# A Mamba block with a ReLU FFN and eight SwiGLU experts: second softplus kept in PSUM, decays ahead of table loads, weight casts in the front, new engine orders

### What is the reference?

```python
# layer 1: x + mamba(ln1(x)), then h = ln2(x), x + relu(h w1 + b1) w2 + b2
xi, z = split(ln1(x) @ in_proj_w.T, 2)
xc = silu(depthwise_conv(xi, 4 taps) + conv_b)
dt, B, C = split(xc @ x_proj_w.T, [8, 24])
dt = softplus(dt @ dt_proj_w.T + dt_proj_b)
dA = exp(dt[..., None] * A);  dBx = dt[..., None] * B * xc[..., None]   # 16 states
h = dA_t * h + dBx_t;  y_t = sum_n h * C_t                # over 256 steps
y = (y + D * xc) * silu(z);  return y @ out_proj_w.T
# layer 2, after a layernorm of (input + layer 1):
for wg, wu, wd in 8 experts (128 -> 512 -> 128):  acc += (silu(x @ wg) * (x @ wu)) @ wd
return layernorm(x + acc)
```

### What does the change do?

Softplus of chunk 1 is written back into its PSUM bank; VectorE makes `u` from that bank, and ScalarE copies it to SBUF as `dt` after that. Decays 11 and 12 of chunk 0 are made ahead of the two table loads around that softplus; 13 and 14 follow them, then the copy. The high parts of experts 0 and 1 are cast by VectorE in the front instead of by ScalarE, GpSimd splits expert 0 there, and expert 0's weights are loaded ahead of two small ones. TensorE runs 23 warming matmuls at its start instead of 29. All five order tables are new (cut here).

```diff
--- before.py
+++ after.py
...
-PE_AT = {"c 2": -39.3, "conv 1": -39.2, "c 3": -38.4, "z 1": -38, "x_proj 1": -37.2, "c 4": -37, "dt_proj 1": -34.1,
...
+PE_AT = {"c 2": -38.6, "conv 1": -38.5, "c 3": -37.55, "z 1": -37.2, "x_proj 1": -36.55, "c 4": -34.55,
+         "dt_proj 1": -33.85, "c 5": -33.55, "c 6": -29.2, "c 7": -28.85, "c 8": -24.2, "c 9": -7.2, "c 10": -6.6,
...
-DVE_AT = {"split_bc 1": -36.1, "dt_x 1": -33.7, "scan 0": -7.7, "scan 1": -7.05, "read 0": -7, "read 1": -6.999,
...
+DVE_AT = {"split_bc 1": -36.2, "dt_x 1": -34.55, "scan 0": -8.55, "read 0": -7.55, "scan 1": -6.85, "read 1": -6.6,
...
-ACT_AT = {"split_hi 0": -37.5, "copy_in 1": -36.5, "split_hi 1": -34.5, "scale_x": -29.5, "aside 2": -26.5,
...
+ACT_AT = {"copy_in 1": -36.85, "aside 2": -24.267, "split_hi 3": -24.133, "aside 3": -23.3, "aside 4": -23.2,
...
+          "aside 10": -22.55, "aside 11": -22.5, "bring 2": -22.45, "aside 12": -22.2, "split_hi 2": -21.55,
+          "scale_x": -21.2, "bring 3": -18.2, "bring 4": -15.55, "aside 13": -14.925, "aside 14": -14.85,
...
-POOL_AT = {"w 1": -57.5, "w 2": -56, "w 3": -52, "w 4": -51.3, "w 5": -50.2, "w 6": -50.1, "w 7": -49, "w 8": -47.4,
-           "w 9": -43.5, "w 10": -43.24, "split_lo 0": -43.2, "w 11": -43.03, "w 12": -43.0002, "split_lo 1": -42.45,
-           "w 13": -41, "w 14": -25.2, "w 15": -15.5, "split_lo 2": -15.3, "w 16": -15, "add_bias": -14.6,
-           "w 17": -14.57, "w 18": -12.1, "w 19": -11, "w 20": -8, "rsqrt 1 0": -7.74, "w 21": -7.02,
-           "split_lo 3": -7, "add 0": -6.6, "w 22": -6.41, "rsqrt 2 0": -6.3, "add 1": -6.2, "add 2": -2.7,
-           "w 23": -2.67, "w 24": -2, "add 3": 0, "w 25": 0.9, "w 26": 0.93, "w 27": 1.5, "add 4": 1.59, "add 5": 2,
-           "split_lo 4": 2.1, "w 28": 3, "add 6": 3.4, "add 7": 3.56, "add 8": 4.4, "add 9": 5.4, "w 29": 5.5,
-           "split_lo 5": 5.6, "split_lo 6": 5.7, "add 10": 5.74, "add 11": 5.9, "w 30": 7, "split_down 0": 7.0196,
-           "w 31": 7.02, "split_down 1": 8, "split_lo 7": 9.9, "split_down 2": 10.3, "split_down 3": 13,
-           "residuals": 13.57, "rsqrt 1 1": 14.96, "rsqrt 2 1": 18, "split_down 4": 19.5, "split_down 5": 20,
-           "split_down 6": 21, "split_down 7": 31}
+POOL_AT = {"w 1": -83.2, "w 2": -82.85, "w 3": -80.55, "w 4": -79.85, "w 5": -62.85, "add_bias": -58.267,
+           "w 6": -58.133, "w 7": -55.55, "w 8": -54.85, "split_lo 1": -49.2, "w 9": -33.55, "w 10": -32.85,
+           "w 11": -31.85, "w 12": -29.55, "w 13": -28.85, "w 14": -28.55, "w 15": -26.2, "w 16": -24.9,
+           "w 17": -24.8, "w 18": -23.55, "split_lo 2": -23.2, "w 19": -21.85, "split_lo 3": -20.2, "w 20": -19.94,
+           "rsqrt 1 0": -19.88, "add 0": -19.82, "w 21": -19.76, "w 22": -9.85, "add 1": -6.6, "add 2": -6.5,
+           "rsqrt 2 0": -6.267, "w 23": -6.133, "w 24": -5.55, "w 25": -5.2, "add 3": -4.55, "add 4": -2.65,
+           "w 26": -2.6, "w 27": -2.55, "split_lo 4": -2.5, "add 5": -2.45, "w 28": -2.267, "add 6": -2.133,
+           "w 29": -1.55, "add 7": -1.2, "add 8": -0.55, "w 30": 1.45, "add 9": 1.8, "split_lo 5": 2.733,
+           "add 10": 2.867, "add 11": 3.075, "split_down 0": 3.15, "w 31": 3.225, "split_lo 6": 8.45,
+           "split_lo 7": 10.45, "split_down 1": 11.8, "residuals": 12.8, "rsqrt 1 1": 13.45, "split_down 2": 26.1,
+           "split_down 3": 26.2, "rsqrt 2 1": 28.15, "split_down 4": 28.8, "split_down 5": 30.15,
+           "split_down 6": 32.45, "split_down 7": 32.8}
...
@@ -206,7 +209,7 @@
             sem("xnT_ready"), sem("conv_done"), sem("z_done"), sem("xc_ready"), sem("sz_ready"))
         xproj_done, bc_hi, bc_ready, bc_rows, dt_done = (
             sem("xproj_done"), sem("bc_hi"), sem("bc_ready"), sem("bc_rows"), sem("dt_done"))
-        dt_ready, u_ready, dx_ready = sem("dt_ready"), sem("u_ready"), sem("dx_ready")
+        dt_ready, dt_in_bank, u_ready, dx_ready = sem("dt_ready"), sem("dt_in_bank"), sem("u_ready"), sem("dx_ready")
 
         b_spread, c_spread = sem("b_spread"), sem("c_spread")
         b_copied = [sem("b_copied0"), sem("b_copied1")]
@@ -310,9 +313,10 @@
                 sp.dma_start(xf[:, c, :, :], x[c, :, :].rearrange("(j p) d -> p j d", p=P)).then_inc(x_loaded[c], DMA)
                 if c == 0:
                     sp.dma_start(win_sb[:, :], win).then_inc(win_loaded, DMA)
+            load_expert(0)
             sp.dma_start(xproj_sb[:, :, :], xproj.rearrange("(t p) n -> p t n", p=P)).then_inc(xproj_loaded, DMA)
             sp.dma_start(dtw[:, :], dtproj).then_inc(dtw_loaded, DMA)
-            for e in range(STAGE_RING):
+            for e in range(1, STAGE_RING):
                 load_expert(e)
             for name, numbers in placed(SP_AT, 0, 99):
                 if name == "expert":
@@ -540,7 +544,7 @@
 
 
             pe.wait_ge(zeroed, 1)
-            wake(29, ps_y)
+            wake(23, ps_y)
             turn1(0, ps_d[2])
             wake(4, ps_y)
             in_proj(0, 1, ps_d[1][:, 0:L])
@@ -608,6 +612,7 @@
             add_in(xb[:, 0, :, :], ps_y, False)
             out_proj(0, ps_y, False)
             pe.wait_ge(dt_ready, NT * NCH)
+            pe.wait_ge(u_ready, NCH)
             wake(17, ps_m)
             turn23(1, 0, ps_e[2])
             wake(6, ps_m)
@@ -675,6 +680,16 @@
                 act.wait_ge(dt_done, c + 1)
                 for t in range(NT):
                     fn(dt[:, c, tile(t)], src[:, tile(t)], ACT.Softplus, bias=col("dt_b", t)).then_inc(dt_ready, 1)
+
+            def softplus_in_place(src):
+
+                act.wait_ge(dt_done, NCH)
+                for t in range(NT):
+                    fn(src[:, tile(t)], src[:, tile(t)], ACT.Softplus, bias=col("dt_b", t)).then_inc(dt_in_bank, 1)
+
+            def take_dt(src):
+                act.wait_ge(u_ready, NCH)
+                fn(dt[:, 1, :], src[:, :], ACT.Copy).then_inc(dt_ready, NT)
 
             def exps(g, dst, s):
                 c, n = divmod(g, NS)
@@ -809,13 +824,18 @@
             beside(-22, -21)
             silu_z(1)
             nc.scalar.preload_act_table_set("exp_and_others")
-            for n in range(8, 11):
+            for n in range(8, 13):
                 direct(n)
                 beside(n - 40, n - 39)
             nc.scalar.preload_act_table_set("softplus")
-            softplus(1, ps_f)
+            softplus_in_place(ps_f)
             nc.scalar.preload_act_table_set("exp_and_others")
-            for n in range(11, NS + DIRECT):
+            direct(13)
+            beside(-27, -26)
+            direct(14)
+            take_dt(ps_f)
+            beside(-26, -25)
+            for n in range(15, NS + DIRECT):
                 direct(n)
                 beside(n - 40, n - 39)
             evac2(0, ps_e[2])
@@ -908,8 +928,12 @@
                 nc.vector.tensor_copy(bc_raw[:, :], src[0:BC, 0:L]).then_inc(bc_rows, 1)
 
             def dt_x(c):
-                dve.wait_ge(dt_ready, NT * (c + 1))
-                tt(u[:, c, :], dt[:, c, :], xc[:, c, :], ALU.mult).then_inc(u_ready, 1)
+                if c == 0:
+                    dve.wait_ge(dt_ready, NT)
+                    tt(u[:, c, :], dt[:, c, :], xc[:, c, :], ALU.mult).then_inc(u_ready, 1)
+                else:
+                    dve.wait_ge(dt_in_bank, NT)
+                    tt(u[:, c, :], ps_f[:, :], xc[:, c, :], ALU.mult).then_inc(u_ready, 1)
 
             def dbx():
                 dve.wait_ge(u_ready, 1)
@@ -1012,9 +1036,11 @@
             convolve(ps_d[0])
             norm1_end(1)
             split_dtw()
+            split_hi(0)
             evac1(1, ps_d[2])
             clean_ring()
             split_bc(0, ps_c[1])
+            split_hi(1)
             dt_x(0)
             dbx()
             copy_b()
@@ -1155,6 +1181,7 @@
             nc.gpsimd.tensor_copy(ident_r[:, :], ident[:, :]).then_inc(consts_made, 1)
             rsqrt(0, 0)
             rsqrt(0, 1)
+            split_lo(0)
             def beside(start, end):
                 for name, numbers in placed(POOL_AT, start, end):
                     if name == "w":
```

More of the change, by code:

```diff
@@ L25 @@
 PACKED = _at
-PE_AT = {"c 2": -39.3, "conv 1": -39.2, "c 3": -38.4, "z 1": -38, "x_proj 1": -37.2, "c 4": -37, "dt_proj 1": -34.1,
[4 rows of a table removed]
-         "turn_y": 19}
-DVE_AT = {"split_bc 1": -36.1, "dt_x 1": -33.7, "scan 0": -7.7, "scan 1": -7.05, "read 0": -7, "read 1": -6.999,
[6 rows of a table removed]
-ACT_AT = {"split_hi 0": -37.5, "copy_in 1": -36.5, "split_hi 1": -34.5, "scale_x": -29.5, "aside 2": -26.5,
[6 rows of a table removed]
-          "split_down 1": 10, "split_down 2": 11, "split_down 3": 12, "turned_h": 13, "relu 0": 13.6, "relu 1": 13.7,
-          "relu 2": 14.8, "relu 3": 14.9, "high_x": 15.5, "split_down 4": 15.7, "split_down 5": 16,
-          "split_down 6": 17, "take_sum": 17.1, "split_down 7": 18}
-POOL_AT = {"w 1": -57.5, "w 2": -56, "w 3": -52, "w 4": -51.3, "w 5": -50.2, "w 6": -50.1, "w 7": -49, "w 8": -47.4,
[10 rows of a table removed]
```

(13 more changed lines are left out.)

### What did one profiled run look like?

The page is one execution under the profiler, slowest core; times in us unless marked ns, Lnnn a source line. Parts: engine busy times, 40 slices in busy tenths (PEclk is TensorE's granted clock), DMA queues, the critical chain, the costliest instruction groups (busy, mean ns, idle before and its releaser), DMA issues.

```text
span 159.2 us, 2802 instructions; the slowest of 8 cores (158.7 to 159.2 us)
## 1 busy us (share of the span) xinstructions
PE 142.8 (90%) x942; PEld 119.3 (75%) x942; DVE 110.5 (69%) x194; ACT 100.8 (63%) x194; POOL 94.1 (59%) x90
## 2 busy tenths in 40 slices
PE   7997869899667999978999999999999999999970
PEld 5675647455333879767998996688979999999960
DVE  1466899995999593889999845661456656776631
ACT  5667999999999728683757652115348555555400
POOL 4400498999299997899999999980135500200001
PEclk9999999999999999999999999999999999999997
DMA  4790697006996655300053000000000000001001
GB/s 121 166 305 20 109 271 207 13 13 184 232 212 170 223 151 191 120 0 4 0 161 39 0 6 0 0 0 0 4 0 0 4 0 0 0 4 33 0 2 33
DMA packets 11506, 11.94 MB, mean 75 GB/s; under 512 B 1213, under 2 KB 7397, under 8 KB 11493
## 3 DMA queue, kind: packets, MB, share of 16 engines
q1 hardware_dynamic: 11205, 11.68, 27.4%
q10 hardware_dynamic: 288, 0.09, 0.3%
HBM read 11.45 MB, written 0.33 MB: 74 GB/s over the span
## 4 chain that ended last, share of the span: by engine, by line
PE 44%; POOL 19%; DVE 13%; issue 12%; ACT 8%; POOLq 1%; DVEq 0%; ACTq 0%
POOL w_lo L1134 5%; POOL slots L1109 4%; POOL chain L1118 4%; PE ps_y L346 4%; ACT ps_d L683 4%; PE ps_d L477 3%; PE ps_d L473 3%; PE ps_d L474 3%; POOL wd_lo L1140 3%; DVE slots L927 3%; PE ps_f L514 2%; PE ps_f L513 2%; PE ps_f L512 2%; PE ps_f L368 2%; DVE slots L936 2%
## 5 line engine op out<-in xcount | busy, mean ns | idle before, releaser
L1109 POOL TENSOR_TENSOR slots<-u,b_rep 128x512 f32<-128x512 f32 x31 | 39.1, 1279 | 14.3 <-DVE b_rep L920 9.5
L927 DVE TENSOR_TENSOR_SCAN slots<-ps_d,slots 128x512 f32<-128x512 f32 (+1 forms) x33 | 37.9, 1175 | 5.3 <-ACT ps_d L683 2.2
L473 PE MATMUL ps_d<-x_hi,w_lo 128*128 128x256 f32 x84 | 24.9, 297 | 1.7 <-DVE hm L987 1.0
L1091 POOL TENSOR_SCALAR ve<-mv 128x2 f32<-128x2 f32 x8 | 1.8, 222 | 40.7 <-DVE mv L853 40.7
L737 ACT ACTIVATE sg<-ps_d 128x512 f32<-128x512 f32 x21 | 12.5, 594 | 17.9 <-PE ps_d L477 17.9
L477 PE MATMUL ps_d<-x_lo,w_hi 128*128 128x256 f32 x84 | 23.5, 279 | 0.0
L474 PE MATMUL ps_d<-x_hi,w_hi 128*128 128x256 f32 x84 | 23.3, 278 | 0.0
L987 DVE TENSOR_TENSOR hm<-sg,ps_d 128x512 f32<-128x512 f32 x21 | 14.3, 679 | 7.7 <-PE ps_d L477 6.4
L1134 POOL TENSOR_TENSOR w_lo<-w_stage,w_hi 128x1024 fp32r<-128x1024 f32 x8 | 19.0, 2377 | 0.0
L423 PE MATMUL ps_y<-slots,ident 128*128 128x512 f32 x30 | 15.3, 603 | 3.7 <-DVE slots L936 3.7
L473 PEld LDWEIGHTS ps_d<-x_hi,w_lo 128*128 128x128 f32 x84 | 15.8, 188 | 3.1 <-issue 2.1
(11 more groups left out here) (173 smaller groups left out, 349.2 us busy)
## 6 DMA issues: line engine op xcount, KB each, us to landing
b_rep<-bc_dram SPq DMA_DIRECT2D x14, 256.0 KB, 6.9
w_stage<-wg SPq DMA_DIRECT2D x8, 256.0 KB, 4.9
w_stage<-wu SPq DMA_DIRECT2D x8, 256.0 KB, 6.1
w_down<-wd SPq DMA_DIRECT2D x8, 256.0 KB, 7.5
w_sb<-w SPq DMA_DIRECT2D x2, 256.0 KB, 7.2
xf<-x SPq DMA_DIRECT2D x2, 128.0 KB, 3.7
win_sb<-win SPq DMA_DIRECT2D x1, 256.0 KB, 4.8
out<-xn SPq DMA_DIRECT2D x2, 128.0 KB, 2.0
```

The costliest lines, as they stand in the source:

```text
L473: mm(dst[:, tile(i)], w_lo[:, e, part, f], x_hi[:, c, :], start=True, stop=False)
L927: nc.vector.tensor_tensor_scan(slot(g)[:, at], decay(g)[:, at], slot(g)[:, at], 0.0, ALU.mult, ALU.add).then_inc(scanned, 1)
L1109: tt(both(slot(g)), both(u[:, c, :]), twice(b_rep[:, q % B_RING, tile(g % 2)]), ALU.mult).then_inc(w_ready, 1)
```

### How fast was the old version?

| what | before |
|---|---|
| median of 3 runs | 160.86 us (160.56 to 161.62) |
| span of the profiled execution, slowest core | 159.2 us (cores 158.7 to 159.2) |
| TensorE busy | 142.8 us (90%) |
| VectorE busy | 110.5 us (69%) |
| ScalarE busy | 100.8 us (63%) |
| GpSimd busy | 94.1 us (59%) |
| chain that ended last | PE 44%, POOL 19%, DVE 13%, issue 12%, ACT 8% |
| HBM read | 11.45 MB |

### Did it help?

Change in run time: -3.8%.

The kernel takes 154.77 us (median of 4 runs, 154.68 to 154.83) against 160.86 us before (median of 3 runs): ratio 0.962, 95% interval 0.959 to 0.9651, 6.1 us less. Medians and ratios in this document leave out runs in which one die showed a lower clock or the time was far above the others of the same kernel; with the one such run of the kernel before, 165.04 us, its median is 161.24 us.

What follows compares the result with a forecast made beforehand. It took VectorE's chunk 0 scans (to about 51 us) and a nearly full TensorE (68 to 118 us) as carrying the change: 160.9 - 3.0 - 2.0 is 155.9 us; expected 156.0 us, from 153.5 to 159.8.

Steps and rivals of the forecast that it cites:

- VectorE's two waits: Chunk 0's scans: VectorE's 1.76 us wait for a decay and 2.00 us of u's time would both be saved.
- the first 3 us: End of chunk 0's scans: 3.0 us earlier, net of the 0.8 us charged for casts in VectorE's front.
- the doubt: Before the norm: GpSimd must finish three splits and twenty products; one 2.35 us split leaves, a 3.17 us wait shows room.
- The tail moves along whole: From the end of chunk 0's scans to the experts: 17 us of small steps should move along whole.
- The front, charged 0.8 us: VectorE's front: two 1024-column casts, perhaps 0.7 us each, the second mostly fitting a 1.26 us wait; 0.8 us charged.
- The experts, 2.0 us: Experts: reordered GpSimd splits and products end chunk 1's scans sooner; 2.0 us gained, TensorE having 1.66 us idle in 68 to 80.
- u's 2 us: Chunk 0's scan stage: u took 2.69 against 0.69 us, begun after a GpSimd split; reading PSUM should return 2.00 us.

### Why was the prediction right in its result and wrong in its shares?

It forecast 156.0 us, from 153.5 to 159.8, with 3.0 us gained before the experts and 2.0 us in them. Measured were 154.77 us; the gain was 6.1 us by the times, and in the medians of the eight cores 3.3 us came before the experts and 3.3 us in them.

**The main cause is the new orders, of GpSimd's list above all, with the front that they need.** The new orders on the old code gave 157.8 us, ratio 0.9814: 3.0 us on the slowest core, with all of the 3.3 us in the experts (from chunk 0's to chunk 1's 50.4 us before, 47.1 us with the new orders alone). The new code with the old orders gave 161.6 us, ratio 1.0008: nothing. The rest needs both. Before the experts the step that counts is the norm behind the gate, which needs GpSimd's reciprocal root: the root was ready 3.0 us earlier, since GpSimd stood idle 2.0 us instead of 4.85 ahead of it, with the same number of products and splits. With the front alone undone (casts and split at old places, loads adjusted) the kernel took 159.4 us, ratio 0.9905. In the experts the chunk 1 products stand ahead of weight splits; with one product put behind two weight splits and three sums, and little else changed, the kernel took 158.4 us, and with GpSimd's old order from the experts on 160.85 us, ratio 0.9995. These losses (4.6, 3.6 and 6.0 us) add up to more than the 6.1 us gained: each part counts only while the others are there. The chain that ended last ran over GpSimd for 19% of the span before, for 2% after.

**VectorE's two waits, called the source of the first 3 us: the step that failed.** The prediction took 1.76 us for the decay and 2.00 us for u off the path. The gate of chunk 0 did come 3.97 us earlier. But in the kernel before, a core 1.65 us ahead at the gate was 0.13 us ahead at the norm, where it waited for GpSimd; on a core with the long u the root was ready only 0.5 us before VectorE came, and GpSimd had stood 0.63 us for that u. So the two waits alone could give about 1 us at the norm, an estimate from these two rows. Putting the decays back cost about 0.4 us (ratio 0.9643 against 0.962), putting u back to SBUF about 0.2 us (0.9633); neither is clear of the noise, and both together were not tried.

**GpSimd "the doubt": named, but on the wrong side.** The prediction listed what GpSimd must finish before the norm and the split that leaves its list, and took it for a risk to a gain made elsewhere. It was the limit: the root moved by 3.0 us, the norm and the start of the experts by 3.3 us. The prediction also took the split that leaves for room in GpSimd's list; another split took its place before the norm. The timelines of GpSimd and VectorE, laid side by side at the norm on two cores, would have shown it.

**How the split in the front helps: in part by the loads.** With the front undone GpSimd had one split more before the norm and the norm came 2.6 us later, 56.37 us instead of 53.78. But GpSimd was done with that split at about 42.1 us, when the products behind it had begun at 41.8 in the new kernel (medians); it then stood another 0.6 to 3.5 us, with u long ready. The load of chunk 1's B rows was issued 2.6 us later in that kernel (38.6 instead of 36.0 us), behind weight loads that had waited for the late split. How the loss parts between GpSimd's work and the loads stays open.

**The tail moves along whole: not quite.** Of 3.97 us at the gate, 3.32 us reached the experts; on core 2 of the new kernel VectorE waits 2.69 us for the root. With the new code and the old orders, of 1.8 us at the gate 0.4 us reached them: on the core looked at, ScalarE, late with chunk 1's decays, held up the FFN.

**The front, charged 0.8 us, measured 0.5 to 0.7 us.** With casts and split out of the front the first scan came at 17.29 and 17.09 us (two kernels) instead of 17.82. A cast took 0.69 us (0.7 was estimated) and 0.95 us beside GpSimd's split. Not priced were the six warming matmuls fewer (29 to 23): VectorE's convolution started at 8.56 us instead of 9.19 (medians), about what the casts cost, so the first scan came no later than before (17.82 and 17.89). On core 6, the slowest, it started at 10.37 us, as the four matmul records ahead of it took 2.05 us instead of 1.10; what the 23 are worth was not tried.

**The experts, 2.0 us: mis-sized, 3.3 us measured.** The size was read from TensorE's idle, 1.66 us in 12 us. From the start of chunk 0's experts to that of chunk 1's TensorE stood 2.1 us on core 0 before and 0.1 us on core 6 after, so the idle was read about rightly. The remaining 1.3 us are time in which TensorE showed as busy, 48.3 us before and 46.9 after with about as many matmuls; why it was shorter is not shown, and the ends of matmuls are modelled. How a late product acts is shown: the scans stand in VectorE's list ahead of the experts' products, so it stops VectorE and then TensorE. With one product put behind two splits and three sums, VectorE waited 3.60 us for it, TensorE stood 1.7 us for a sum of GpSimd's and 1.2 us for a product of VectorE's, and the kernel took about 3.6 us longer.

**How u's 2 us came about: right.** In these traces a VectorE operation that reads two SBUF operands waits for GpSimd's running one. It took 2.78, 2.69 or 1.13 us beside a 2.35 us split, 1.01 us beside a 1.26 us product, 0.68 us from PSUM, and the split it ran into on core 3 took 2.82 us instead of 2.35. The Trainium skill, page "SBUF — State Buffer", section "Who interferes with whom", has the rule: a VectorE instruction with two SBUF inputs contends with a GpSimd instruction that reads SBUF, the one issued later blocks until the first ends, and one with at most one SBUF input does not contend, outside the two-port modes. The traces agree with it, but for core 3 and two others like it, where both operations got longer.

### What carries over to other kernels?

Before a wait is priced, follow the work behind it to the next place where another engine's result joins, and ask when that engine gets there; comparing two cores that differ in just that wait answers it without a run. In a kernel of fixed instruction lists the order of the lists can be worth more than the code, even that of the engine with the least busy time (GpSimd, 59% of the span), and code that frees an engine shows nothing until the orders use it. When something is moved, look for every load that waits for it: with casts and split out of the front and one weight load still ahead of the B rows the kernel took 165.9 us; with that load behind the B rows, and the next split four products later, it took 159.4. The difference, 6.5 us, is more than the whole change gained.

### What did the runs show of the hardware?

A wait of TensorE costs more than itself once the clock falls. In the kernel with the front undone TensorE stood 1.5 and 1.9 us on two cores, and the granted clock stayed at 1.00 (2.4 GHz); with old code and new orders a wait of 2.1 us left it at 1.00 too. On the other six cores TensorE stood 2.7 to 4.4 us, and the granted clock fell to 0.50 (1.2 GHz) for a while. From the norm to the experts it took 9.82 us on the two cores whose clock stayed, 10.9 to 11.2 us on four others, and 12.15 and 12.18 us on the two that stood 3.6 and 4.4 us and had a clock of 0.72 on average from 56 to 68 us. So the low clock came with 1.0 to 2.4 us on top of the wait. The length of the wait did not decide it alone: another core that stood 4.4 us had 0.86 on average, as had the one that stood 2.7 us.

That kernel (159.4 us) was even slower than the one with old code and new orders (157.8 us), although VectorE reached its gate 2.5 us sooner in it: coming earlier to a wait for GpSimd only made TensorE's pause longer. The intervals of the two ratios touch (0.9872), so the order of the two is likely, not shown.
